# A graph kernel's edge counting: whole one-hot rows, earlier key gathers, later node tables, and chunk ends counted on ScalarE

### What does this kernel compute?

```python
deg = jnp.zeros(n).at[src].add(ones_e).at[dst].add(ones_e)
deg_inv_sqrt = 1.0 / jnp.sqrt(jnp.maximum(deg, 1e-05))
coef = deg_inv_sqrt[src] * deg_inv_sqrt[dst]
...
out = x - jnp.zeros_like(x).at[src].add(msg_s) - jnp.zeros_like(x).at[dst].add(msg_d)
```

### Which lines change?

Four things are done. The one-hots are laid out with the node index innermost, so that each matmul reads a whole row; for this the keys are stored twice side by side and compared pairwise. The two matmuls that follow the search run inside the counting loop, after its fourth part, and VectorE cuts the rows there, so that GpSimd can gather the keys while the last fifth of the groups is counted. The node tables and `b2p` are made behind `ended_ready`, where GpSimd writes its marks. Of the two chunk-end counts, the one of the last keys is done by ScalarE as a sum of signs. `place`, `iota_lo`, `many`, `wide_x` and `rest_x` change their place in memory or go.

```diff
-        hot_lo = [sb(f"hot_lo{e}", [P, P, TH], BF16, of=pa) for e in range(2)]
-        hot_hi = [sb(f"hot_hi{e}", [P, NB, T], BF16, of=pa) for e in range(2)]
-        src_lohi = [sb(f"src_lohi{h}", [P, EP], BF16, of=pa) for h in range(2)]
+        src_lohi = [sb(f"src_lohi{h}", [P, EP, 2], BF16, of=pa) for h in range(2)]
+        hot_lo = [sb(f"hot_lo{e}", [P, TH, P], BF16, of=pa) for e in range(2)]
+        hot_hi = [sb(f"hot_hi{e}", [P, T, NB], BF16, of=pa) for e in range(2)]
...
 # GpSimd: iota_lo is no longer made; the iota of place is made before the probes
+            make(pool.iota(place[:, :], pattern=[[1, WID]], ...))
+            pool.sem_inc(place_made, 1)
...
 # ScalarE, before at_ready
+            act.wait_ge(cuts_ready, 1)
+            act.wait_ge(sorted_ready, 1)
+            chunk_ends = sorted_keys[:, :].rearrange("p (k c) -> p k c", c=CH)[:, :, CH - 1]
+            for n in range(1, NW + 1):
+                last = act.activation(signs[:, n % 4, :], chunk_ends, ACT.Sign, bias=cut_at[:, n:n + 1], accum_out=rear_sum[:, n:n + 1])
+                if n % 4 == 3 or n == NW:
+                    last.then_inc(rear_summed, 1)
+                    act.wait_ge(rear_summed, n // 4 + 1)
...
 # TensorE
-                    mm(ps_cnt[:, 0:NB], hot_lo[e][:, :, t], hot_hi[e][:, :, t], start=False, stop=False)
+                    mm(ps_cnt[:, 0:NB], hot_lo[e][:, t, :], hot_hi[e][:, t, :], start=False, stop=False)
...
-                    last = mm(ps_cnt[:, NB:2 * NB], step_lo[e][:, t, :], hot_hi[e][:, :, TH + t], start=False, stop=False)
+                    last = mm(ps_cnt[:, NB:2 * NB], step_lo[e][:, t, :], hot_hi[e][:, TH + t, :], start=False, stop=False)
...
-            with pe.Fori(0, GROUPS // 2) as i:
+            with pe.Fori(0, PAIRS[PROBES]) as i:
                 for e in range(2):
                     count_group(i * 2 + e, e)
+            pe.wait_ge(consts_ready, 1)
+            pe.wait_ge(start_ready, 1)
+            mm(ps_edge, first[:, :], start[:, :], start=True, stop=True).then_inc(edge_ready, 1)
+            mm(ps_next, follow[:, :], start[:, 0:NB], start=True, stop=False)
+            mm(ps_next, wrap[:, :], start[:, 1:NB + 1], start=False, stop=True).then_inc(next_ready, 1)
+            with pe.Fori(PAIRS[PROBES], GROUPS // 2) as i:
+                for e in range(2):
+                    count_group(i * 2 + e, e)
...
 # VectorE
-            step(v.tensor_copy(src_lohi[0][:, :], split_i[:, :]))
+            step(v.tensor_copy(src_lohi[0][:, :, :], split_i[:, :].unsqueeze(2).to_broadcast([P, EP, 2])))
...
-                v.tensor_tensor(hot_lo[e][:, :, :], lo.to_broadcast([P, P, TH]), iota_lo[:, :, 0:TH], ALU.is_equal)
-                v.tensor_tensor(hot_hi[e][:, :, :], hi.to_broadcast([P, NB, T]), iota_lo[:, 0:NB, :], ALU.is_equal).then_inc(hot_ready, 1)
+                for to, of, n, w in ((hot_lo[e], src_lohi[0], TH, P), (hot_hi[e], src_lohi[1], T, NB)):
+                    shape = [P, n, w // 2, 2]
+                    last = v.tensor_tensor(to[:, :, :].rearrange("p t (j k) -> p t j k", k=2),
+                                           of[:, bass.ds(col, n), :].unsqueeze(2).to_broadcast(shape),
+                                           iota_b[:, 0:w].rearrange("p (j k) -> p j k", k=2).unsqueeze(1).to_broadcast(shape), ALU.is_equal)
+                last.then_inc(hot_ready, 1)
...
                 if s < PROBES:
                     probe(s)
+                if s == PROBES - 1:
+                    cut_rows()      # edge ... seg_idx, row_diag: moved here from behind b2p
...
+            v.tensor_scalar(cut_at[:, :], iota_f[:, 0:NW + 1], -65536.0, 0.5, ALU.mult, ALU.add).then_inc(cuts_ready, 1)
...
-            junk = place[:, :].rearrange("p (n k) -> p n k", k=CPR)
+            junk = place[:, 0:4 * CPR].rearrange("p (n k) -> p n k", k=CPR)
             for n in range(1, NW + 1):
-                for c, (end, to) in enumerate(((0, fore), (CH - 1, rear))):
-                    last = v.tensor_scalar(junk[:, 2 * n % CH + c, :], chunks[:, :, end], float(n << 16), None, ALU.is_lt, ALU.add,
-                                           accum_out=to[:, n:n + 1])
+                last = v.tensor_scalar(junk[:, n % 4, :], chunks[:, :, 0], float(n << 16), None, ALU.is_lt, ALU.add,
+                                       accum_out=fore[:, n:n + 1])
...
+            dve.wait_ge(rear_summed, NW // 4 + 1)
+            step(v.tensor_scalar(rear[:, :], rear_sum[:, :], -0.5, 0.5 * CPR, ALU.mult, ALU.add))
...
             last.then_inc(ended_ready, 1)
+            # wide_x, split(0, ...) and b2p: moved here from behind dinv
```

More of the change, by code:

```diff
@@ L127, in gnn_kernel @@
         b2_one = sb("b2_one", [P, 2 * D], BF16)
+        po = ExitStack()
+        ctx.enter_context(po)
+        place = sb("place", [P, WID], of=po)
         pa = ExitStack()
         ctx.enter_context(pa)
-        follow = sb("follow", [P, P], of=pa)
-        wrap = sb("wrap", [P, P], of=pa)
-        differ = sb("differ", [P, P], of=pa)
         src_i = sb("src_i", [P, EP], I32, of=pa)
@@ L138, in gnn_kernel @@
         key_f = sb("key_f", [P, EP], of=pa)
+        follow = sb("follow", [P, P], of=pa)
+        wrap = sb("wrap", [P, P], of=pa)
+        differ = sb("differ", [P, P], of=pa)
         dst_f = sb("dst_f", [P, EPAD], of=pa)
@@ L152, in gnn_kernel @@
         probe_i = sb("probe_i", [P, NB], I32, of=pa)
[L153 to L157, removed]
-        src_lohi = [sb(f"src_lohi{h}", [P, EP], BF16, of=pa) for h in range(2)]
-        hot_lo = [sb(f"hot_lo{e}", [P, P, TH], BF16, of=pa) for e in range(2)]
+        src_lohi = [sb(f"src_lohi{h}", [P, EP, 2], BF16, of=pa) for h in range(2)]
+        hot_lo = [sb(f"hot_lo{e}", [P, TH, P], BF16, of=pa) for e in range(2)]
         step_lo = [sb(f"step_lo{e}", [P, TS, P], BF16, of=pa) for e in range(2)]
-        hot_hi = [sb(f"hot_hi{e}", [P, NB, T], BF16, of=pa) for e in range(2)]
+        hot_hi = [sb(f"hot_hi{e}", [P, T, NB], BF16, of=pa) for e in range(2)]
         step_at = [sb(f"step_at{e}", [P, TS], of=pa) for e in range(2)]
-        iota_lo = sb("iota_lo", [P, P, T], BF16, of=pa)
         pa.close()
@@ L169, in gnn_kernel @@
         keys = [sb(f"keys{e}", [P, WID], of=pb) for e in range(2)]
-        place = sb("place", [P, WID], of=pb)
         place_i = place[:, :].bitcast(I32)
-        dst_perm = sb("dst_perm", [P, COLS, P], BF16, of=pb)
-        list_zero = sb("list_zero", [P, CH * RW], BF16, of=pb)
         edge = sb("edge", [P, NW + 1], of=pb)
@@ L180, in gnn_kernel @@
         steps_of = sb("steps_of", [P, SEGS], of=pb)
-        many = sb("many", [P, NW, SEGS], of=pb)
+        many = keys[1][:, 0:NW * SEGS].rearrange("p (b s) -> p b s", s=SEGS)
         small = [sb(f"small{i}", [P, NW + 1], of=pb) for i in range(4)]
@@ L191, in gnn_kernel @@
         seg_idx = sb("seg_idx", [P, COLS], I32, of=pb)
+        dst_perm = sb("dst_perm", [P, COLS, P], BF16, of=pb)
         fore = sb("fore", [P, NW + 1], of=pb)
         rear = sb("rear", [P, NW + 1], of=pb)
+        rear_sum = sb("rear_sum", [P, NW + 1], of=pb)
+        cut_at = sb("cut_at", [P, NW + 1], of=pb)
+        signs = sb("signs", [P, 4, CPR], BF16, of=pb)
         runs = sb("runs", [P, 2 * NW], of=pb)
@@ L223, in gnn_kernel @@
         pb.close()
+        po.close()
         pc = ExitStack()
@@ L345, in gnn_kernel @@
         sorted_ready, sorted_stored = sem("sorted_ready"), sem("sorted_stored")
+        cuts_ready, rear_summed = sem("cuts_ready"), sem("rear_summed")
         runs_ready, runs_summed = sem("runs_ready"), sem("runs_summed")
@@ L416, in gnn_kernel @@
         LAST = G // 4 - 1
+        PAIRS = [1 + s * (GROUPS // 2 - 1) // (PROBES + 1) for s in range(PROBES + 2)]
         p3_done = sem("p3_done")
         sorted_keys = keys[sum(n + 1 for n in range((WID - 1).bit_length())) % 2]
+        spare_keys = keys[1 - sum(n + 1 for n in range((WID - 1).bit_length())) % 2]
+        wide_x, rest_x = (of[:, 0:NB * 2 * D].rearrange("p (h c) -> p h c", c=2 * D) for of in (spare_keys, place))
         block = ctx.enter_context(nc.Block())
@@ L540, in _ @@
             for to, pattern, base, by in (
-                (iota_lo[:, :, :], [[1, P], [0, T]], 0, 0), (iota_f[:, :], [[1, P]], 0, 0),
+                (iota_f[:, :], [[1, P]], 0, 0),
                 (iota_b[:, :], [[1, 2 * P]], 0, 0), (slot_id[:, :], [[P, 2]], 0, 1),
@@ L552, in _ @@
             pool.sem_inc(consts_ready, 1)
+            make(pool.iota(place[:, :], pattern=[[1, WID]], base=0, channel_multiplier=0, allow_small_or_imprecise_dtypes=True))
+            pool.sem_inc(place_made, 1)
             def gather(into, table, index):
@@ L568, in _ @@
             pool.wait_ge(keys_stored, 16)
-            make(pool.iota(place[:, :], pattern=[[1, WID]], base=0, channel_multiplier=0, allow_small_or_imprecise_dtypes=True))
-            pool.sem_inc(place_made, 1)
             for c in range(COLS):
@@ L914, in _ @@
```

(90 more changed lines are left out.)

### Where does the old version spend its time?

How to read it: one execution, slowest core, us unless ns; L and a number is a source line. 1 busy time by engine, 2 the same in 40 slices (tenths; PEclk the granted TensorE clock), 3 DMA queues, 4 the chain that set the end, 5 groups by cost and what they waited for, 6 DMA issues and landing times.

```text
span 8859.7 us, 312539 instructions
## 1 busy us (share of the span) xinstructions
PE 5566.6 (63%) x115811; PEld 4953.9 (56%) x116055; DVE 7165.0 (81%) x11568; ACT 5313.2 (60%) x12211; POOL 3562.6 (40%) x2803
## 2 busy tenths in 40 slices
PE   7970000898879889998889954445554444554443
PEld 5760000888867777777777744434544444554443
DVE  6777993444479999999999977779997778998777
ACT  4640000222258888888888878874557775556776
POOL 4501004777723333333333346650007772004765
PEclk9999999899877777788777755555555555555555
DMA  3000000899933333333333322245662225663224
GB/s 44 13 5 12 0 18 24 317 334 330 331 121 102 106 101 106 102 106 102 106 104 104 104 63 65 65 54 154 178 175 65 65 65 101 179 177 105 65 64 53
DMA packets 524396, 971.25 MB, mean 110 GB/s; under 512 B 134852, under 2 KB 349060, under 8 KB 507156
## 3 DMA queue, kind: packets, MB, share of 16 engines
q1 hardware_dynamic: 376532, 717.71, 25.0%
q0 software_dynamic: 127872, 252.39, 13.4%
q10 hardware_dynamic: 19904, 0.13, 0.2%
HBM read 684.63 MB, written 285.30 MB: 109 GB/s over the span
## 4 chain that ended last, share of the span: by engine, by line
DVE 31%; issue 20%; PE 15%; DMA 11%; POOL 9%; DVEq 6%; ACTq 4%; ACT 3%; SPq 0%; POOLq 0%
POOL got L555 8%; DMA val_rows<-val_out 5%; PE ps L1067 4%; PE ps L904 4%; DVEq L1535 4%; DMA dw_in<-dst_wide 4%; PE ps L961 4%; ACTq L859 3%; DVE lane_hotb L1531 2%; DVE keys L1309 2%; DVE keys L1310 2%; DVE acc L1540 2%; DVE whole L1624 2%; DVE mirr L1628 2%; DVE low L1631 2%
## 5 line engine op out<-in xcount | busy, mean ns | idle before, releaser
L1531 DVE TENSOR_TENSOR lane_hotb<-rel_all,iota_b 128x1024 bf16<-128x1024 bf16 (+1 forms) x2196 | 1608.5, 733 | 555.8 <-issue 416.3
L1067 PE MATMUL ps<-got,lane_hotb 128*128 128x48 bf16 x23424 | 1067.4, 215 | 1240.3 <-DVE lane_hotb L1531 1140.1
L555 POOL DMA_INDIRECT got<-val_rows,dst_idx x976 | 1108.2, 1135 | 1755.3 <-DMA val_rows<-val_out 1371.5
L1067 PEld LDWEIGHTS ps<-got,lane_hotb 128*128 128x128 bf16 x23424 | 973.6, 117 | 1334.2 <-DVE acc L1540 1223.8
L555 POOL DMA_INDIRECT xs_buf<-xd_rows,src_idx x488 | 871.8, 1786 | 1815.9 <-DVE mirr L1628 1671.7
L1735 DVE TENSOR_SCALAR wide_hotb<-sw_inb,slot_id 128x2048 bf16<-128x2048 uint8 x976 | 1190.7, 1282 | 68.2 <-DMA sw_inb<-src_byte 62.2
L1101 PE MATMUL ps<-wide_tabb,wide_hotb 128*128 128x48 bf16 x15616 | 711.8, 215 | 567.5 <-DVE wide_hotb L1735 360.1
L671 ACT ACTIVATE row_tab<-parts 128x192 bf16 x128 | 46.4, 363 | 1619.8 <-DVE xd_out L1477 909.7
L1101 PEld LDWEIGHTS ps<-wide_tabb,wide_hotb 128*128 128x128 bf16 x15616 | 649.2, 118 | 630.3 <-issue 470.0
L822 ACT ACTIVATE apartb<-iota_b,rel_negb 128x256 bf16<-128x256 bf16 x2196 | 956.0, 498 | 33.2
L1040 PEld LDWEIGHTS ps<-w2c,hid 128*128 128x128 f32 x7808 | 952.0, 199 | 13.6
(11 more groups left out here) (356 smaller groups left out, 10659.0 us busy)
## 6 DMA issues: line engine op xcount, KB each, us to landing
dw_in<-dst_wide SPq DMA_DIRECT2D x128, 1312.0 KB
xd_rows<-xd_out SPq DMA_DIRECT2D x128, 984.0 KB
sw_in<-src_wide SPq DMA_DIRECT2D x244, 512.0 KB, 4.7
sw_inb<-src_byte SPq DMA_DIRECT2D x488, 256.0 KB, 3.9
val_rows<-val_out SPq DMA_DIRECT2D x488, 192.0 KB, 2.6
msg_rows<-msg_out SPq DMA_DIRECT2D x244, 200.0 KB, 2.3
got<-val_rows,dst_idx POOLq DMA_INDIRECT x976
src_key<-chunk_keys,src_idx POOLq DMA_INDIRECT x488
```

The costliest lines, as they stand in the source:

```text
L555: return pool.indirect_dma_start(out=into, out_offset=None, in_=table, in_offset=bass.IndirectOffsetOnAxis(index, 0))
L1067: last = mm(ps_sum[q % 2 * 2 + h][:, half * 3 * D:(half + 1) * 3 * D], lane_hot2[s][:, h * CH + t, half * P:(half + 1) * P], got[q % 4][:, ...
L1531: return v.tensor_tensor(to.rearrange("p t (j k) -> p t j k", k=2), rel.unsqueeze(2).to_broadcast(shape), iota_b[:, :].rearrange("p (j k) ...
```

### How fast was the old version?

| what | value |
|---|---|
| median time | 8855.19 us |
| the profiled execution's own time | 8861.48 us |
| its span | 8859.7 us |
| mean granted clock of TensorE | 0.716 |
| busy: TensorE, VectorE | 5566.6 us (63%), 7165.0 us (81%) |
| busy: ScalarE, GpSimd | 5313.2 us (60%), 3562.6 us (40%) |
| first key compare of the sort stage begins | 717.11 us |
| chunk-end counts | 1243 to 1367 us |

### What did the forecast say?

TensorE was taken to bound the edge counting before the sort, with VectorE or ScalarE the new bound. Savings of 145 + 57 + 18 + 62 - 12 = 270 us gave 8585 us, range 8535 to 8640.

### Did it help?

Change in run time: -3.2%.

The changed kernel takes 8564.95 us (median of 8 runs, 8562.72 to 8571.40); the kernel before takes 8850.29 us on the same chip (8 runs). The ratio is 0.9678, with a 95% interval of 0.9667 to 0.9688: 285 us less.

The account below looks back on a forecast made before the run.

Parts of the forecast that it names:

- counting: Edge counting before the sort: 125 groups at 3.2 us each instead of TensorE's 4.36 us, 145 us saved.
- gathers: Key gathers before the sort, 52 us with nothing else running, go under the last 27 groups with the place iota; 57 us saved.
- tables: Node tables, about 18 us of VectorE work before the key gathers, move under GpSimd's marks; 18 us saved.
- chunk counts: Chunk-end counts after the sort: half of the 123.3 us goes to ScalarE, which starts in the sort's tail; 62 us saved.
- key copies: Doubled key copies for the new one-hot layout: a cost of about 9 us.
- probe gathers: Probe gathers during counting that no longer fit between fewer microseconds of counting: a cost of a few us.
- the streamed operand's stride: Counting matmuls, 174 ns each: the strided streamed operand was blamed; whole rows should put TensorE far below VectorE's pace.
- The pace of counting: Edge counting: VectorE some 2.9 us a group, ScalarE 2.8 plus table-load gaps, near 3.2; 3.2 us taken, 3.0 or 3.5 likelier misses.
- The forecast's way to slower: Counting compares lose their fast rate, over 5 us a group, about 130 us back; later clock falls; 8900 us; slower 0.02.

### Why was the prediction right, and where its terms were off?

The forecast was 8585 us, range 8535 to 8640; measured were 8564.95 us. Its sum was 145 (counting) + 57 (gathers) + 18 (tables) + 62 (chunk counts) - 12 (key copies, 9, and probe gathers, 3) = 270 us; measured were 285 us by the medians and 294 us between the two profiled executions, whose ledger the points below use. The mechanisms were right; that the sum came so near is in part luck, since misses of opposite sign offset each other: + 59 us for the pace, + 12 for the start, + 4 for the end of the counting, - 28 for the waits for probe gathers, - 11 for the probes' own work, - 10 for the tables, - 1 for the chunk counts. That is + 25 by these roundings, where 294 less 270 is 24.

**Main cause: the streamed operand's stride.** The forecast said that TensorE bounds the counting because it reads the streamed one-hot at a stride; it argued so from the matmuls whose weights had no stride, which were no faster (352 ns each from start to end, the others 355). That was right. With the new layout alone, nothing moved, the kernel took 8655.3 us against 8826.2 us on the same chip, 171 us less, which is 60% of the full change's 284 us there. With the streamed one-hot alone put back at a stride the matmuls took 171 ns each again and the kernel 8699.4 us; with the weights alone at a stride it took 8540.9 us, the same as the full change (whose ratio gives 8542 us on that chip). The run of 18 matmuls fell from 3.17 us to 1.65 us where TensorE's clock is at its lower level (1.2 GHz) and 0.98 us at the upper (2.4 GHz). For the old run the clock reads 1.00, but a small fp32 product right behind it takes 0.74 us, as where the clock reads 0.50 (0.75), and not the 0.46 us of the upper level. So the stride itself is most likely 3.17 against 1.65 us, or 174 against 92 ns a matmul, and the step to 54 ns is a clock that rose; no run has the strided matmul at a level known to be the upper one. Even at 92 ns a group of 25 takes 2.3 us, less than VectorE's 2.7. In the Trainium skill, page "SBUF — State Buffer", section "Door 1: The DMA port swizzle", a note says that SBUF reads have lines of 16 bytes and each step to a new line costs extra; the old `hot_hi` stepped 50 bytes from column to column, and the trace agrees for the streamed side (174 against 92 ns or less), while the weights, at 36 bytes a step, cost only 2 ns more at the lower level and 20 at the upper. That the line is the reason no run here shows.

**The pace of counting, forecast 3.2 us a group, was 2.70 us.** This is the term that was mis-sized: from 4.37 to 2.70 us (the mean over the 118 groups that no probe delays) over 122 groups is 204 us, not 145. The forecast took ScalarE for the bound, at 2.8 us a group and gaps before its table loads. A row of the kernel before (50 to 1400 us) does give 49.5 us of idle time before 62 table loads, but the timeline shows that this is one wait, before the first load:

```profile
L650 ACT ACT_TABLE_LOAD x62 | 79.5, 1283 | 50.6 <-issue 49.5
```

```profile
49.67 1.28 ACT L650 ACT_TABLE_LOAD   x1 [49.51 <-issue]
```

In the changed kernel ScalarE has no gap at its loads, and VectorE none between its groups, each of which begins with `step_at`:

```profile
441.95 0.17 DVE L1171 TENSOR_SCALAR step_at<-src_lohi 128x7 f32 x1
...
442.95 1.28 ACT L653 ACT_TABLE_LOAD   x1
...
444.24 4.20 ACT L653 ACTIVATE step_lo<-iota_f,step_at 128x128 bf16<-128x128 f32 x14
444.63 0.17 DVE L1171 TENSOR_SCALAR step_at<-src_lohi 128x7 f32 x1
...
447.32 0.17 DVE L1171 TENSOR_SCALAR step_at<-src_lohi 128x7 f32 x1
...
448.46 1.28 ACT L653 ACT_TABLE_LOAD   x1
```

A pair of groups takes VectorE 5.37 us (441.95 to 447.32) and ScalarE 5.51 us (442.95 to 448.46), of which it works 5.48. VectorE sets the pace: it waits for TensorE only 5.4 us in all, and ScalarE, which falls 0.14 us behind in each pair, catches up while VectorE does the work of a probe. With the weights alone at a stride, where one compare on VectorE is slower, its pair took 5.50 us and the sort began 7.2 us later. TensorE is the free engine.

**"A few us" for probe gathers was 30.6 us.** The forecast expected that some gathers would no longer fit between two probes; it missed how they behave beside a full VectorE. The waits of the changed kernel from 50 to 470 us (total, times, longest):

```profile
DVE found L1188 <- DMA found<-dst_blocks,probe_i: 27.3, 2, 24.8
...
DVE found L1188 <- DMA found<-dst_samples,probe_i: 3.3, 1, 3.3
```

Nearly all of it is one wait of 24.8 us. Before it, 16 gathers took 2.1 to 2.4 us where the others take 1.03, as the timeline shows:

```profile
219.03 1.03 POOL L560 DMA_INDIRECT found<-dst_blocks,probe_i  x1 [0.31 <-issue]
...
223.29 2.19 POOL L560 DMA_INDIRECT found<-dst_blocks,probe_i  x1 [3.22 <-issue]
...
225.78 2.36 POOL L560 DMA_INDIRECT found<-dst_blocks,probe_i  x1 [0.30 <-issue]
225.89 1.42 DVE L1175 TENSOR_TENSOR hot_hi<-src_lohi,iota_b 128x2450 bf16<-128x2450 bf16 x1
227.24 0.15 DVE L1171 TENSOR_SCALAR step_at<-src_lohi 128x7 f32 x1
227.31 1.34 DVE L1175 TENSOR_TENSOR hot_lo<-src_lohi,iota_b 128x2304 bf16<-128x2304 bf16 x1
...
228.45 2.38 POOL L560 DMA_INDIRECT found<-dst_blocks,probe_i  x1 [0.30 <-issue]
```

From there on one gather starts for every two compares (2.68 us apart), where before the gap one started for every compare (1.34 us apart). When VectorE stops at 264.9 us to wait for the gathers, the next takes 0.94 us. With the streamed one-hot alone at a stride, where VectorE idles 1.4 us in each group, there is no such wait. That GpSimd is held by VectorE's instructions is read from this timing, and no run takes it apart. The slow phase begins behind a gap of 3.22 us, before the sixteenth gather of the third probe. A gap of 3.2 to 3.4 us stands before the same gather in every kernel of this case, and in the six that count at this pace the slow phase follows; in the kernel before, whose VectorE idles, it doesn't:

```profile
299.96 0.95 POOL L555 DMA_INDIRECT found<-dst_blocks,probe_i  x1 [3.27 <-issue]
```

So the gap alone does not slow the gathers; where it comes from is open.

The probes' own work on VectorE, four times 7.5 us, also stands in full now. Before, each probe delayed the groups by only 4.8 us, since TensorE still had work of the groups before it; that is 11 us more, a term that the forecast did not have.

**The start: a loss of 9 us was expected, and none came.** The doubled key copies take 6.67 us in place of 1.79 each, as forecast, and the first compare comes 9.2 us later. But ScalarE's first step only comes at 47 to 50 us in both kernels, behind its weight loads, so that all of it is hidden; the third group starts 2.9 us earlier. At the other end, the last matmul comes 3.9 us after VectorE starts the last group, where it came 8.3 us after. The layout's account is thus 204 (pace) - 31 (gather waits) - 11 (probe work) + 3 (start) + 4 (end) = 169 us, and the run with it alone showed 170.6 us up to the sort.

**Gathers and tables: right before the sort, not under the marks.** Up to the sort the moved work gave 75.2 us (546.5 to 471.3 us, from the run with the layout alone to the full change), as the forecast's 57 + 18. With the rows cut behind the counting, and so the gathers too, the sort started 48.3 us later and the kernel took 8589.3 us, where the full change's ratio gives 8541 us on that chip. But the tables moved under GpSimd's marks hold those up. In the changed kernel:

```profile
1076.86 3.42 DVE L1291 TENSOR_TENSOR place<-keys,parts 128x3136 f32<-128x3136 f32 x1
1077.25 4.98 POOL L578 DMA_INDIRECT dst_list<-val_dst,put_dst  x1 [0.31 <-issue]
1080.32 1.79 DVE L1285 CAST parts<-place 128x3136 bf16<-128x3136 f32 x1
1082.15 3.43 DVE L1291 TENSOR_TENSOR place<-place,parts 128x3136 f32<-128x3136 f32 x1
1082.53 4.99 POOL L578 DMA_INDIRECT src_list<-val_src,put_src  x1 [0.30 <-issue]
```

A mark that takes 0.97 us alone takes 5 us and ends with VectorE's cast (1082.23 and 1082.11 us). With the tables put back before the sort the marks took 127.5 us in place of 137.9 and the sort began 18.1 us later, so the move gained 8 us where 18 were forecast; so small a sum is seen in the traces and not in the kernel's times. The Trainium skill, "SBUF — State Buffer", section "SBUF: two separate sides", says that VectorE and GpSimd share a pair of SBUF ports as an exclusive lock; VectorE takes it in a mode that uses two ports, or with two SBUF inputs against a GpSimd operation that reads SBUF, and in the first case GpSimd cannot write the descriptors of its own DMAs either. By that rule a mark can wait for the subtraction and for the cast, and the trace agrees for these marks; which of the two cases holds a mark no run here shows.

**Chunk counts: right.** Forecast 62 us; with the last keys back on VectorE the stretch from the end of the sort to the first mark grew by 60.8 us and the kernel took 8597.1 us, where the full change's ratio gives 8541 us on that chip. ScalarE's 49 counts take 81 us (1469 ns and 187 ns for reading the sum), more than VectorE's, but start 18 us earlier, at 979.7 us, and are done at 1053.2 us, while VectorE counts until 1060.2.

**The forecast's way to slower did not come.** It was that the compares lose their fast rate, at over 5 us a group. They kept it (1353 and 1430 ns). The price given to it did not add up: 5 us a group is 1.8 us above the 3.2 of the forecast, 225 us over 125 groups and not 130, which leads to 8810 us; for 8900 us a group has to take 5.7 us, or the lower clock of the later stages has to cost 90 us, a figure that the forecast does not give. Nor did the clock of the later stages fall: it reads 0.66 behind the loaded lists in both kernels, and the time from the loaded lists to the end is 7354.8 us before and 7356.7 us after.

### What carries over to other kernels?

Where matmuls of few columns bound a stage, divide the stage by the number of matmuls and look at the stride of the streamed operand first: here 174 ns became 92 (clock at its lower level) and 54 (at the upper) by putting the streamed index innermost, and the weights' stride cost at most 20 ns. Before comparing two such lengths, compare a matmul that the change leaves alone: it tells the clock's level where the reading doesn't. Before adding up idle time of a row per instruction, look whether it is one wait: 49.5 us over 62 loads was a single late start. Work moved under GpSimd's DMA issues isn't free when it is VectorE's: here it kept 8 of 18 us. Check each mark's or gather's length beside it. And when the engine that bounded a stage is set free, work that hid under it, here that of the probes, comes to stand in full.

### What was not expected of the hardware?

- Gathers issued beside back-to-back compares fell in step with them: one per compare (1.34 us), and after a gap one per two compares (2.68 us) for 43 us, until VectorE paused.
- A mark of 0.97 us took 5 us beside an fp32 subtraction of 3136 elements (3.43 us) and a cast (1.79 us).
- TensorE was busy all the time in the old counting, with matmuls that read at a stride, and the lengths of small fp32 matmuls right behind it are those of the clock's lower level (1.2 GHz), though the clock reads 1.00 there. With whole rows TensorE was busy 36.7 of 55 us, and its clock stood at the upper level (2.4 GHz) for parts of the counting (mean 0.75 in the stretch shown); a run of 18 matmuls took 0.98 us there and 1.65 us at the lower level.
- The clock reads 1.00 at the head of each of the two traces, for about 1550 us before and 59 us after, while matmuls have the lengths of the lower level (0.74 us for two of `cum` before; 1.65 us a run after). Why is open. With 0.50 in those stretches the mean clock would be 0.63 before and 0.65 after, an estimate, in place of 0.716 and 0.649: it rose a little, and did not fall.
